# Sorting layer 0's edges as two lists, the second during the edge stage of the first

**Trace summary.** How to read it: one execution, slowest core, us unless ns; L and a number is a source line. 1 busy time by engine, 2 the same in 40 slices (tenths; PEclk the granted TensorE clock), 3 DMA queues, 4 the chain that set the end, 5 groups by cost and what they waited for, 6 DMA issues and landing times. The chain is left out here.

```text
span 5005.5 us, 70270 instructions
## 1 busy us (share of the span) xinstructions
PE 3443.0 (69%) x14438; PEld 2105.0 (42%) x14438; DVE 2739.6 (55%) x6173; ACT 1091.1 (22%) x2533; POOL 3258.2 (65%) x3466
## 2 busy tenths in 40 slices
PE   2511388888888888888858766666666666666644
PEld 1511144444444444444447644444444444444433
DVE  8899766666666666666634333333333333333337
ACT  1300011111111111111125422222222222222223
POOL 0000377777777777777757477777777777777765
PEclk9755699999999999999989888888888888888865
DMA  3100277777777777777744355555555555555534
GB/s 88 37 0 0 96 262 262 262 262 262 263 263 263 263 263 263 263 263 262 263 146 143 120 154 163 157 156 158 157 155 157 159 158 159 153 158 161 157 112 120
DMA packets 393031, 896.55 MB, mean 179 GB/s; under 512 B 88092, under 2 KB 127428, under 8 KB 392868
## 3 DMA queue, kind: packets, MB, share of 16 engines
q1 hardware_dynamic: 221300, 554.54, 30.0%
q0 software_dynamic: 112896, 237.98, 18.4%
q10 hardware_dynamic: 58800, 103.64, 6.2%
HBM read 356.27 MB, written 539.54 MB: 179 GB/s over the span
## 5 line engine op out<-in xcount | busy, mean ns | idle before, releaser
L648 POOL DMA_INDIRECT e_rows<-h_dram,e_staged x1564 | 1481.5, 947 | 1041.8 <-DVE e_staged L641 642.2
L648 POOL DMA_INDIRECT e_rows<-message_dram,e_staged x1564 | 1476.3, 944 | 524.3 <-issue 443.8
L744 DVE SCALAR_TENSOR_TENSOR e_best<-e_best,mask,e_z 128x512 f32<-128x512 f32 x1564 | 1168.8, 747 | 646.6 <-PE e_z L702 466.6
L702 PE MATMUL e_z<-fc_w,e_hT 128*128 128x512 f32 x3128 | 1408.6, 593 | 0.0
L914 PE MATMUL e_z<-e_rows,ident_wide 128*128 128x512 f32 x782 | 525.1, 759 | 520.5 <-DMA e_rows<-message_dram,e_staged 520.0
L702 PEld LDWEIGHTS e_z<-fc_w,e_hT 128*128 128x128 f32 x3128 | 564.4, 190 | 562.6 <-issue 463.9
L641 DVE COPY e_staged<-index 128x4 int32 (+1 forms) x784 | 164.1, 210 | 985.2 <-PE e_z L917 979.8
L974 DVE SCALAR_TENSOR_TENSOR e_total<-e_total,mask,e_message 128x128 f32<-128x128 f32 x1564 | 542.4, 347 | 270.7 <-ACT e_message L944 98.3
L724 ACT COPY e_hT<-e_turned 128x512 f32<-128x512 f32 x391 | 228.8, 585 | 1994.2 <-PE e_turned L694 1810.5
L917 PEld LDWEIGHTS e_z<-wm_attr,e_attrT 128*128 128x128 f32 x3128 | 497.0, 226 | 246.8 <-issue 246.8
L917 PE MATMUL e_z<-wm_attr,e_attrT 128*128 128x128 f32 x3128 | 489.7, 308 | 0.0
(11 more groups left out here) (181 smaller groups left out, 2297.2 us busy)
## 6 DMA issues: line engine op xcount, KB each, us to landing
best_dram<-e_best SPq DMA_DIRECT2D x782, 512.0 KB, 3.4
result_dram<-e_total ACTq DMA_DIRECT2D x391, 256.0 KB
e_attr<-in_edge_attr_dram SPq DMA_DIRECT2D x391, 224.0 KB
e_rows<-h_dram,e_staged POOLq DMA_INDIRECT x1564
e_rows<-message_dram,e_staged POOLq DMA_INDIRECT x1564
e_attr<-in_edge_attr_dram SPq DMA_DIRECT2D x391, 30.0 KB
h_dram<-h SPq DMA_DIRECT2D x14, 448.0 KB, 3.0
message_dram<-between_message SPq DMA_DIRECT2D x14, 448.0 KB
```

The costliest lines, as they stand in the source:

```text
L648: pool.indirect_dma_start(rows[:, ch, j, :], None, table, bass.IndirectOffsetOnAxis(staged[:, ch, j:j + 1], 0)).then_inc(landed[ch], 16)
L702: mm = pe.matmul(z[j][:], hT[:, k, j, :], mem.fc_w[:], start=True, stop=True).then_inc(z_ready[j], 1)
L744: dve.scalar_tensor_tensor(best[:, ch, :, j, :], state, mem.mask[0][:, bass.ds(column(r, ch, j, 1), 1)], z[j][:].rearrange("p (i h) -> p i ...
```

**Timings so far.**

| What | Value |
|---|---|
| time, median of 3 runs | 5012.72 us (5012.39 to 5012.86) |
| the profiled execution's own time | 5007.29 us |
| its span in the profile | 5005.5 us |
| busy: TensorE, VectorE, ScalarE, GpSimd | 3443.0, 2739.6, 1091.1, 3258.2 us |
| 100 to 520 us: TensorE, VectorE, GpSimd busy, granted clock | 134.20, 385.81, 0.00 us, 0.61 |
| 1000 to 1500 us: the same | 437.11, 333.73, 377.93 us, 1.00 |
| 2600 to 2650 us: the same | 39.64, 21.25, 37.50 us, 0.96 |

**Task.**

```python
# layer 0: h = relu(layernorm(x)), gathered by dst, reduced by src
neighbors_repr = relu(h[dst] @ fc_w + fc_b)                  # 200000 x 512
agg = maximum(segment_max(neighbors_repr, src, n_nodes), 0)
x = x + concat([h, agg], axis=1) @ weights_matrix
# layer 1: h = relu(layernorm(x)), gathered by src, reduced by dst (already sorted)
msg = relu(concat([h[src], edge_attr], axis=-1) @ W_msg + b_msg)
mean_msg = segment_sum(msg, dst, n_nodes) / maximum(counts, 1)[:, None]
u = concat([h, mean_msg], axis=-1) @ W_upd + b_upd
x = x + relu(layernorm(u) * gamma + beta + h)
```

**Change tried.** The edges of layer 0 become two lists of 128 runs, of 784 and 780 columns, each sorted apart in rows of 1024 keys. Only the first is sorted ahead of the edge stage. The second is sorted on VectorE and turned on TensorE during the edge stage, in portions of one compare step (one or two portions ahead of each group's scan), then stored, loaded and unpacked there; the tables of all lists are made in such portions too. The edge stage and the stage between the layers are unrolled; GpSimd takes its indices straight from the index table and not from a staged copy. Each node's maximum now comes from two tables, gathered whole (512 columns each) and merged by a max on VectorE; a node without edges in a list reads a row of -1e30. The statistics of x are taken by ScalarE (a sum, then a square about the mean), with reciprocal and shift left to VectorE between portions.

```diff
-ROW = 2048
+ROW = 1024
...
+        first, second = 784, 780
+        self.lists = (EdgeList(0, 0, P * first, first, 2), EdgeList(1, P * first, edges - P * first, second, 2),
+                      EdgeList(BY_DST, 0, edges, first + second, 4))
...
+def make_keys(of, dve):
+    rows_src, rows_dst = of.mem.rows[of.edges.n]
+    bits = of.keys[1][:].bitcast(I32)
+    dve.tensor_scalar(bits, rows_src[:], NODE_BITS, ONE_BIT, ALU.logical_shift_left, ALU.bitwise_or
+                      ).then_inc(of.keys_made, 1)
+    dve.wait_ge(of.keys_made, 1)
+    dve.tensor_tensor(bits, bits, rows_dst[:], ALU.bitwise_or).then_inc(of.keys_made, 1)
+    yield
+    dve.wait_ge(of.keys_made, 2)
+    dve.tensor_scalar(of.keys[0][:], of.keys[1][:], of.mem.odd_sign[:, 0:1], None, ALU.mult
+                      ).then_inc(of.keys_made, 1)
+    yield
+
+def sort_keys(of, dve):
+    keys, step, n, turns = of.keys, 0, 0, 0
+    dve.wait_ge(of.keys_made, 3)
+    def halves(a, stride, mirrored):
+        v = a[:].rearrange("p (g two j) -> p g two j", two=2, j=stride)
+        return v[:, :, 0, :], v[:, :, 1, ::-1] if mirrored else v[:, :, 1, :]
+    def compare(stride, mirrored=False, last=False):
+        nonlocal n, step
+        low, high = halves(keys[step % 2], stride, mirrored)
+        low_to, high_to = halves(keys[(step + 1) % 2], stride, mirrored)
+        step += 1
+        reach(dve, of.compared, n)
+        if last:
+            g = low.shape[1] // 2
+            for part in (slice(0, g), slice(g, 2 * g)):
+                dve.tensor_tensor(low_to[:, part], low[:, part], high[:, part], ALU.min).then_inc(of.merged, 1)
+                dve.tensor_tensor(high_to[:, part], low[:, part], high[:, part], ALU.max).then_inc(of.merged, 1)
+            return
+        dve.tensor_tensor(low_to, low, high, ALU.min).then_inc(of.compared, 1)
+        dve.tensor_tensor(high_to, low, high, ALU.max).then_inc(of.compared, 1)
+        n += 2
+    def empty(q, m, signed):
+        dve.wait_ge(of.turned, QUARTERS * turns + q + 1)
+        to = keys[(step + 1) % 2][:, q * GROUP:(q + 1) * GROUP]
+        bank = of.banks[q % len(of.banks)]
+        if signed:
+            dve.tensor_tensor(to.rearrange("p (b r) -> p b r", r=P), bank[:].rearrange("p (b r) -> p b r", r=P),
+                              of.mem.flip[:, m:m + 1, :].to_broadcast([P, 4, P]), ALU.mult).then_inc(of.emptied, 1)
+        else:
+            dve.tensor_copy(to, bank[:]).then_inc(of.emptied, 1)
+    for level in range(1, ROW_LEVELS + 1):
+        compare(1 << (level - 1), mirrored=True)
+        yield
+        for j in range(level - 2, -1, -1):
+            compare(1 << j, last=(level == ROW_LEVELS and j == 0))
+            yield
+    for m in range(1, MERGES + 1):
+        for strides, signed in ((m, True), (ROW_LEVELS, False)):
+            empty(0, m, signed)
+            yield
+            empty(1, m, signed)
+            turns += 1
+            step += 1
+            dve.wait_ge(of.emptied, QUARTERS * turns)
+            for j in range(strides - 1, -1, -1):
+                compare(1 << j, last=j == 0)
+                yield
+    assert step % 2 == 1
...
+def turn_keys(of, pe):
+    steps, turns = ROW_LEVELS * (ROW_LEVELS + 1) // 2, 0
+    def turn(q):
+        pe.wait_ge(of.merged, 4 * turns + 2 * q + 2)
+        if len(of.banks) == 1:
+            reach(pe, of.emptied, QUARTERS * turns + q)
+        bank = of.banks[q % len(of.banks)]
+        for b in range(4):
+            c = (q * 4 + b) * P
+            t = pe.transpose(bank[:, b * P:(b + 1) * P], of.keys[steps % 2][:, c:c + P], of.mem.ident)
+        t.then_inc(of.turned, 1)
+    for _ in range(steps - 1):
+        yield False
+    for m in range(1, MERGES + 1):
+        for strides in (m, ROW_LEVELS):
+            turn(0)
+            yield False
+            turn(1)
+            steps += 1 + strides
+            turns += 1
+            yield True
+            for _ in range(strides - 1):
+                yield False
+    yield False
...
+def store_keys(of, queue):
+    queue.wait_ge(of.merged, LAST_MERGED)
+    queue.dma_start(of.mem.key_dram[of.edges.n].rearrange("(r c) -> r c", c=ROW), of.keys[1][:]
+                    ).then_inc(of.stored, 16)
+
+def load_sorted(of, queue):
+    queue.wait_ge(of.stored, 16)
+    queue.dma_start(of.runs, of.mem.key_dram[of.edges.n][0:of.edges.rows].rearrange(
+        "(p t) -> p t", t=of.edges.columns)).then_inc(of.landed, 16)
+
+def unpack(of, dve, unpacked, index_made, segments_made, mask_made):
+    mem, n, T = of.mem, of.edges.n, of.edges.columns
+    mask = mem.mask[n]
+    bits, src = of.runs.bitcast(I32), mem.segments[n]
+    dve.wait_ge(of.landed, 16)
+    dve.tensor_scalar(mem.index[n][:], bits, PAD, None, ALU.bitwise_and).then_inc(index_made, 1)
+    dve.tensor_scalar(of.field, bits, NODE_BITS, PAD, ALU.logical_shift_right, ALU.bitwise_and
+                      ).then_inc(unpacked, 1)
+    dve.wait_ge(unpacked, 1)
+    dve.tensor_copy(src[:], of.field).then_inc(segments_made, 1)
+    yield
+    dve.wait_ge(segments_made, 1)
+    dve.tensor_tensor(mask[:, 1:T], src[:, 1:T], src[:, 0:T - 1], ALU.not_equal).then_inc(unpacked, 1)
+    dve.memset(mask[:, 0:1], 1.0).then_inc(unpacked, 1)
+    dve.wait_ge(unpacked, 3)
+    dve.tensor_scalar(mask[:], mask[:], RESET, None, ALU.mult).then_inc(mask_made, 1)
...
+def fill_run_tables(of, dve):
+    mem, edges, seg = of.mem, of.edges, of.by_segment
+    n, T, keep = edges.n, edges.columns, edges.n == BY_DST
+    length, goes_on, whole, joined, run_value = (of.scratch.small[:, k:k + 1] for k in range(5))
+    same = of.scratch.difference[:, 0:T]
+    steps = of.steps
+    dve.tensor_scalar(same, seg[:], seg[:, 0:1], None, ALU.is_equal).then_inc(steps, 1)
+    dve.wait_ge(steps, 1)
...
+            def measure(b):
+                at = slice(b * BATCH, (b + 1) * BATCH)
+                if b in first_in_part:
+                    part = first_in_part[b]
+                    act.wait_ge(x_landed[part], 32 if part == 2 else 16)
+                for t in range(BATCH):
+                    x_tile, column = tile_of(b, t)
+                    act.activation(junk[:, 0, t, :], x_tile, ACT.Identity, accum_out=total[:, column]
+                                   ).then_inc(totalled, 1)
+                act.wait_ge(totalled, (b + 1) * BATCH)
+                act.mul(centre[:, at], total[:, at], -1.0 / D).then_inc(centred, 1)
+                act.wait_ge(centred, b + 1)
+                for t in range(BATCH):
+                    x_tile, column = tile_of(b, t)
+                    act.activation(junk[:, 1, t, :], x_tile, ACT.Square, bias=centre[:, column],
+                                   accum_out=spread[:, column]).then_inc(squared, 1)
+                act.wait_ge(squared, (b + 1) * BATCH)
+                act.activation(root[:, at], spread[:, at], ACT.Sqrt, bias=mem.eps[:, 0:1], scale=1.0 / D
+                               ).then_inc(rooted, 1)
+            def normalise(b):
+                k = b % 2
+                act.wait_ge(shifted, b + 1)
+                reach(act, h_turned, b - 1)
+                reach(act, h_stored[k], b // 2 * 16)
+                for t in range(BATCH):
+                    x_tile, column = tile_of(b, t)
+                    done = act.activation(h[:, k, t, :], x_tile, ACT.Relu, bias=shift[:, column],
+                                          scale=inverse[:, column])
+                done.then_inc(h_ready, 1)
...
+            def scale_and_shift(b):
+                at = slice(b * BATCH, (b + 1) * BATCH)
+                dve.wait_ge(rooted, b + 1)
+                dve.reciprocal(inverse[:, at], root[:, at]).then_inc(inverted, 1)
+                dve.wait_ge(inverted, b + 1)
+                dve.tensor_tensor(shift[:, at], centre[:, at], inverse[:, at], ALU.mult).then_inc(shifted, 1)
+            for portion, _ in enumerate(sort_keys(of, dve)):
+                if portion % 10 == 4 and 1 <= portion // 10 <= batches:
+                    scale_and_shift(portion // 10 - 1)
...
-                if level == X_LEVEL:
-                    measure_rows_of_x()
...
+SORT_ROUNDS = 47
+SEARCH_EVERY = 3
+
+def between_groups(s, g):
+    return 2 if g < SORT_ROUNDS and g % 3 == 2 else 1
...
+            for g in range(s.groups):
+                ch, (edges, c) = g % CH, column_of(g)
+                if g == first.groups:
+                    pool.wait_ge(index_made, 1)
+                reach(pool, h_turned[ch], g // CH)
                 for j in range(J):
...
+                    pool.indirect_dma_start(rows[:, ch, j, :], None, mem.h_dram,
+                                            bass.IndirectOffsetOnAxis(mem.index[edges.n][:, c + j:c + j + 1], 0)
+                                            ).then_inc(landed[ch], 16)
+        def beside_on_vector(dve):
+            yield from fill_run_tables(tables[0], dve)
+            yield from make_keys(sort, dve)
+            yield from sort_keys(sort, dve)
+            yield
+            yield
```

(285 more changed lines are left out.)

1026 lines of the change are left out of this document (412 added, 614 removed).

**Outcome.** New time over old: 0.9455, so faster.

The kernel takes 4740.3 us (median of four runs, 4737.5 to 4744.4) against 5012.8 us: the ratio is 0.9455, with a 95% interval of 0.9439 to 0.9472.

A forecast was written before the change was run, and what follows sets the result against it. VectorE was taken to bind the time ahead of the layer-0 edges, GpSimd's gathers the edge stage. From 5013 us, 242 saved ahead, 100 added by delayed gathers and 15 by merges gave about 4886; predicted 4885 us, 4795 to 4990.

The forecast's parts named there:

- the two bounds: VectorE binds ahead of the layer-0 edges, first gather at 567.6 us; GpSimd binds the edge stage, gathers 1.25 us each.
- what would disturb the gathers: Edge stage: a gather that began during a tensor_tensor of two SBUF inputs took 2.06 us instead of 0.94.
- 16 us for a batch of seven tiles: ScalarE ahead of the edges: about 21 operations of near 0.48 us a batch, 230 us for all 14, just keeping up.
- the front: Ahead of layer 0's edges: sort some 275 us, first gather at 325 us, 242 us saved.
- the 50 us: Around the first sort: loading ahead, and storing, loading and unpacking behind, before the first gather at 325 us.
- the delay of the gathers: Edge stage: each portion's 1.4 us of compares delays about one gather per group by 0.4 to 0.8 us, +100 with tables.
- 98 merges between the layers: Between the layers: gathers stay 196, and 98 merges of 0.69 us in their way add 15 us.
- The case for slower: Edge stage: gathers and compares exclude each other, each sort group grows 1.75 us, 278 in all, 5064 us; slower 0.08.

**Why the prediction was right in direction and 145 us too high.**

**The main cause.** The kernel became 272 us faster because half of the sort no longer stands ahead of the edge stage. The first gather came at 264.8 us in place of 567.6, and the second half of the sort ran in VectorE's idle time beside gathers that bind the stage. With all the work beside the edges put ahead of them, and nothing else changed, the kernel took 4973.75 us (one run): 233 of the 272 us are the overlap. With the statistics of x put back on VectorE it took 26 us more than the changed kernel (4766.6 against 4740.3 us).

**What held.** The forecast named the two bounds: VectorE ahead of the first gather, GpSimd's gathers behind it. Both were borne out: 26 us of work put back on VectorE moved the first gather by 24.9 us, and the edge stage grew by 41.5 us, the 41.6 us by which its gathers grew. It also named what would disturb the gathers, compares with both inputs in SBUF: with the second sort's compares left out the kernel took 4704.0 us, 36 us less than the changed one. ScalarE kept up with the sort, as forecast, and with more room: it was busy for 178 us ahead of the first gather where the forecast had 230, and VectorE never waited for its roots. The forecast's 16 us for a batch of seven tiles were not worked out rightly, as 21 operations of 0.48 us make 10; the trace has 12.7, since a read of the accumulated sum, 0.19 us, stands behind each operation of the statistics, and two copies of 0.9 us in each batch.

**The step that failed first: the front was sized too long.** The forecast put the first gather at 325 us, from a sort of 275 us and 50 us of loading ahead and storing, loading and unpacking behind. Measured were 244.7 us and 20.1 us (9.5 ahead, 10.6 behind), together 60 us less. The forecast gave no rows for the 50 us. The old front had 36 us ahead and 25 behind, but those held tables, two more stages and arrays of twice the size, all of which the diff moved or cut, and 10 of the 36 were VectorE's wait for the edges to load (8.3 and 1.8 us), which the new trace does not have. In the sort, 138 pairs of compares (the forecast had 139) took 1.33 us each and not twice 0.69, as the second of a pair begins about 0.08 us before the first ends, and the waits for TensorE's turns were 17.5 us where the sum had left about 40.

**The step that failed second: the delay of the gathers.** The forecast had a portion of compares hold up one gather by 0.4 to 0.8 us, 100 us with the tables; the edge stage grew by 41.5 us. The two steps make 119 of the 145 us. The count was right, and the size was not: 153 gathers in the sort's stretch began during a compare, about one in each of the 160 groups, and lost 0.27 us each, 41 us in all. Two things made it small. A gather waits only for the compare that has begun when it begins itself (for the later one where two overlap), and not for the whole row. And it does not wait to that operation's end but to 0.12 us before it. By that rule halving the compares' length lowers the delay although there are twice as many; in halves, the kernel took 4723.2 us, 17 us less. The gather of 2.06 us in the old trace, from which the forecast took its size, had met an operation of 1.38 us, twice the length of those in the sort, and had begun only 0.13 us into it. Its 1.12 us, halved for the shorter operation, are 0.56 us, close to the most that a gather lost here (0.53 us); as gathers begin anywhere in a compare, the average is about half of that, and the forecast had taken something near the most for all.

The Trainium skill's page "SBUF — State Buffer" (section "SBUF: two separate sides") states that VectorE and GpSimd share a pair of ports that an operation locks, among them a VectorE operation with two SBUF inputs against a GpSimd operation that reads SBUF, and that the other "fully blocks". The traces agree for the gather that comes second, to 0.12 us before the compare's end. The other way round they show next to nothing of it: of 276 compares beside the gathers five were longer, by 0.02 to 0.07 us, and the rest kept their 0.68 or 0.69 us although a gather was running or began in them.

**Smaller terms.** The 98 merges between the layers were given 15 us. That was about their price: the gathers there grew from 961 to 1032 ns, 13.9 us in all, and those that began during a merge make 12.0 us of it. But the stretch from first to last gather grew by only 2.0 us, as the forecast had left out a gain. GpSimd's rows between the layers, before (2557 to 2818 us) and after (2297 to 2560 us):

```profile
L1116 POOL DMA_INDIRECT between_rows<-best_dram,between_staged x196 | 188.4, 961 | 68.7 <-issue 55.2 <-POOL between_staged L1111 11.4 <-PE between_best L1195 2.1
L1111 POOL COPY between_staged<-last 128x7 int32 x12 | 3.1, 262 | 0.0
...
L1312 POOL DMA_INDIRECT between_rows<-best_dram,last x196 | 202.3, 1032 | 68.7 <-issue 52.1 <-POOLq L84 9.2 <-PE between_best L1392 7.3
```

Before, GpSimd copied each batch's indices itself; these copies (3.1 us) and the waits behind them (11.4 us) are gone, as the indices now come straight from the table. The stretch to the first gather of layer 1 fell by 8.3 us; no run here shows why.

**The other side.** The case for slower had gathers and compares shut each other out, 1.75 us in a group. It had no ground in the traces: gathers made five compares of 276 longer, by 0.07 us at most, and compares delayed gathers by 41 us in the whole stage, not 278.

**What to carry to other kernels.**

When one engine has idle time in a long stage that another engine binds, work that now stands ahead of the stage can be cut into portions and put there; its price is what it does to the binding engine, so price it per operation of that engine. A delay by a running operation scales with that operation's length, not with the length of the row: read it from one collision in the trace, and shorten the operations where the price matters. When a stage is rebuilt, don't carry over its old set-up and tail as a lump; go through what of them is left.

**What the runs showed of the hardware.**

An indirect gather that begins during a VectorE tensor_tensor of two SBUF inputs ends about 0.94 us after a point 0.12 us before that operation's end (the later one's, where two overlap at its start), whether or not another such operation follows at once (1.02 to 1.03 us in an unbroken row of compares). An emptying from PSUM, or a scan with one input in PSUM, leaves the gather at 0.94 us. Two inputs are not needed: a gather that began at 1176.59 us of the changed kernel, during a cast of 1.02 us from SBUF to SBUF that began at 1176.06, took 1.30 us, again to about 0.13 us before the cast's end. Gathers made five of 276 compares longer, by 0.07 us at most, each by beginning within 0.03 us of the compare's start. Halved compares of 0.42 us kept VectorE busy for 11 us more and brought the gathers from 974 to 960 ns on average.
